# The first head of a batch writes its products straight into the tile of sums

**Profile.** One profiled execution on the slowest core, in us unless ns is written; L12 is line 12 of the kernel. 1 busy time (PEld: TensorE's weight loads), 2 busy tenths in 40 slices (PEclk: granted clock), 3 DMA queues, 4 the chain that ended last, 5 costly groups with the idle time before them and its releaser, 6 DMA issues.

```text
span 2878.6 us, 50878 instructions
## 1 busy us (share of the span) xinstructions
PE 2768.2 (96%) x20202; PEld 2594.5 (90%) x20202; DVE 2278.7 (79%) x3471; ACT 1463.3 (51%) x1883; POOL 1376.1 (48%) x1049
## 2 busy tenths in 40 slices
PE   6999999999999999999999999999999999998896
PEld 5899989998999899998999899999999899987675
DVE  6777798778978898878887897888877888776554
ACT  3455445553555355544555355535554455566561
POOL 4344533544345524653354534553465335447663
PEclk9999999999999999999999999999999999999998
DMA  2556030102112111202111210211110201156675
GB/s 112 204 192 223 13 99 23 32 25 96 37 27 70 56 56 45 73 11 98 38 32 54 96 37 27 70 52 57 34 45 11 97 23 32 55 173 219 211 241 210
DMA packets 96338, 238.04 MB, mean 83 GB/s; under 512 B 19704, under 2 KB 24386, under 8 KB 96102
## 3 DMA queue, kind: packets, MB, share of 16 engines
q1 hardware_dynamic: 87014, 217.84, 23.1%
q0 software_dynamic: 9088, 16.94, 1.7%
HBM read 131.23 MB, written 105.30 MB: 82 GB/s over the span
## 4 chain that ended last, share of the span: by engine, by line
PE 75%; DVE 10%; ACT 4%; issue 4%; POOL 4%; another core or an unknown queue 2%; DMA 1%; SPq 0%; POOLq 0%; DVEq 0%; ACTq 0%
PE PV L748 49%; PE ST L748 13%; PE MX L748 12%; ACT h L1215 1%; DVE rt L1569 1%; DVE E L1564 1%; DVE ul L1523 1%; ACT xr L1215 1%; DVE E L1565 1%; POOL acc L635 1%; POOL rt L628 1%; ACT Eh L1215 0%; DVE mcol L1599 0%; DVE E L1541 0%
## 5 line engine op out<-in xcount | busy, mean ns | idle before, releaser
L635 POOL TENSOR_TENSOR acc<-acc,tmp 128x256 f32<-128x256 f32 x512 | 803.9, 1570 | 1202.0 <-DVE tmp L1614 1200.0
L1215 ACT ACTIVATE Eh<-ST 128x1024 fp32r<-128x1024 f32 x512 | 525.2, 1026 | 736.2 <-PE ST L748 736.2
L1599 DVE TENSOR_REDUCE mcol<-MX 128x1 fp32r<-128x1024 f32 x512 | 625.5, 1222 | 241.5 <-PE MX L748 240.8
L748 PE MATMUL PV<-vh,Eh 128*128 128x258 f32 x4096 | 766.5, 289 | 0.0
L748 PE MATMUL PV<-vh,El 128*128 128x258 f32 x4096 | 746.2, 284 | 0.0
L748 PE MATMUL PV<-vl,Eh 128*128 128x256 f32 x4096 | 736.3, 281 | 4.4 <-DVE vl L1594 4.4
L748 PEld LDWEIGHTS PV<-vh,Eh 128*128 128x128 f32 x4096 | 631.6, 190 | 50.8 <-issue 6.7
L1604 DVE TENSOR_TENSOR El<-E,Eh 128x1024 fp32r<-128x1024 f32 x512 | 643.2, 1256 | 0.4
L748 PEld LDWEIGHTS PV<-vl,Eh 128*128 128x128 f32 x4096 | 597.9, 189 | 6.1 <-DVE vl L1594 6.1
L748 PEld LDWEIGHTS PV<-vh,El 128*128 128x128 f32 x4096 | 597.0, 190 | 0.0
L1215 ACT ACTIVATE E<-ST 128x1024 f32<-128x1024 f32 x512 | 521.5, 1019 | 0.0
(11 more groups left out here) (270 smaller groups left out, 3343.4 us busy)
## 6 DMA issues: line engine op xcount, KB each, us to landing
rows<-xr SPq DMA_DIRECT2D x68, 520.0 KB, 6.4
stk<-rt SPq DMA_DIRECT2D x64, 512.0 KB, 2.8
kst<-stk SPq DMA_DIRECT2D x192, 128.0 KB
qst<-stk SPq DMA_DIRECT2D x192, 128.0 KB
wt<-wall SPq DMA_DIRECT2D x39, 514.0 KB
wt<-wall SPq DMA_DIRECT2D x39, 512.5 KB
xrow<-rows SPq DMA_DIRECT2D x39, 260.0 KB
xr<-in_x_dram SPq DMA_DIRECT2D x8, 512.0 KB, 3.3
```

The source lines that it names most:

```text
L635: nc.gpsimd.tensor_tensor(acc[:, ic, :], acc[:, ic, :], tmp[:, p, :], ALU.add).then_inc(s_acc, 1)
L748: return nc.tensor.matmul(o, w, m, start=start, stop=stop)
L1215: return nc.scalar.activation(o, i, func, **kw)
L1599: nc.vector.tensor_reduce(mcol[:, k % 2, p:p + 1], MX[:, :], AX, ALU.max).then_inc(s_red, 1)
```

**Starting point.**

| what | us |
|---|---|
| time, median of three | 2858.82 |
| span of the profiled execution | 2878.6 |
| PE busy | 2768.2 (96%) |
| VectorE (DVE) busy | 2278.7 (79%) |
| ScalarE (ACT) busy | 1463.3 (51%) |
| GpSimd (POOL) busy | 1376.1 (48%) |
| adding into acc, GpSimd, 512 times | 803.9, 1.57 each |
| products into tmp, VectorE, 512 times | 247.8, 0.484 each |

**Task.**

```python
q, k, v = (split_heads(conv2d(inp, w...)) for w in (wq, wk, wv))   # 8 heads of 32
q = q * cos + rotate_every_two(q) * sin                            # k likewise
attn = softmax(einsum('bhid,bhjd->bhij', q, k) * SCALE)
attn = einsum('bhij,hg->bgij', attn, mix)
out = einsum('bhij,bhjd->bhid', attn, v)
o = conv2d(out, wo) + bo
a, g = split(o, 2, axis=1)
x = x + a * sigmoid(g)
...
```

**Modification.** In the first head of each batch (the first 4 of 32 units) `normalise` writes its product into `acc` itself in place of `tmp`, and GpSimd makes no addition. `acc` is therefore never cleared: the memset of each batch boundary and the one at the start are gone. VectorE's wait for the transposes of the batch before stays, and moves from the place of the memset to just ahead of the first product of the batch. The counts of the semaphores follow: `sums(i)` is the number of additions among the first i products.

```diff
+def sums(i):
+
+    b, rest = divmod(i, 2 * UNITS)
+    return b * (2 * UNITS - 2 * QC) + max(rest - 2 * QC, 0)
...
             def add(n, k, p):
                 ic = k % QC * 2 + p
-                wait(pool, s_nrm, 2 * n + p + 3)
-                wait(pool, s_acc, 2 * n + p + 2)
+                wait(pool, s_nrm, 2 * n + p + 1)
+                wait(pool, s_acc, 2 + sums(2 * n + p))
                 nc.gpsimd.tensor_tensor(acc[:, ic, :], acc[:, ic, :], tmp[:, p, :], ALU.add).then_inc(s_acc, 1)
...
                     for p in range(2):
-                        add(n0 + k, k, p)
+                        if k >= QC or n0 % UNITS > 0:
+                            add(n0 + k, k, p)
...
             def out_transpose(n, hf):
                 if hf == 0:
-                    wait(pe, s_acc, (n + 1) * 2 * UNITS + 2)
+                    wait(pe, s_acc, 2 + sums((n + 1) * 2 * UNITS))
...
                     if jc == 0:
-                        wait(pe, s_nrm, 2 * n + p + 1)
+                        wait(pe, s_nrm, 2 * n + p - 1)
...
                 wait(dve, s_rl, 2 * n + p + 1)
-                wait(dve, s_acc, 2 * n + p + 1)
-                stt(tmp[:, p, :].rearrange("p (g d) -> p g d", d=DH), PV[p][:, 0:INNER].rearrange("p (g d) -> p g d", d=DH),
+                if n % UNITS < QC:
+                    to = acc[:, k % QC * 2 + p, :]
+                else:
+                    wait(dve, s_acc, 2 + sums(max(2 * n + p - 1, 0)))
+                    to = tmp[:, p, :]
+                stt(to.rearrange("p (g d) -> p g d", d=DH), PV[p][:, 0:INNER].rearrange("p (g d) -> p g d", d=DH),
                     rl[:, p:p + 1], m, ALU.mult, ALU.mult).then_inc(s_nrm, 1)
...
-            def clear(n):
+            def emptied(n):
                 wait(dve, s_tr, n * 4 + 4)
-                nc.vector.memset(acc[:, :, :], 0.0)
...
                 rotate(b, 2)
-                if prev is not None:
-                    clear(prev)
                 rot_lo(b, 1)
...
                 exp_lo(n, 0, 1)
+                if prev is not None:
+                    emptied(prev)
...
             dve.wait_ge(s_xin, 1)
-            nc.vector.memset(acc[:, :, :], 0.0).then_inc(s_nrm, 2)
             dve.wait_ge(t_col, 1)
```

More of the change, by code:

```diff
@@ L906, in last_transpose @@
                 if r == 0:
-                    wait(pe, s_acc, B * 2 * UNITS + 2)
+                    wait(pe, s_acc, 2 + sums(B * 2 * UNITS))
                 else:
```

**Predicted.** The prediction took TensorE to set the pace; additions and the start memset counted nothing, 7 boundaries x 0.3 us gave a gain of 2.1 us. Likeliest 2856.6 us, between 2850.5 and 2860; chance 0.73 of within 0.2%.

**After the run.** The kernel needs nearly the same time, 0.19% less.

The changed kernel takes 2855.21 us (median of 12 runs) beside 2860.01 us of the kernel before in the same comparison: a ratio of 0.9981, 95% interval 0.9972 to 0.999. That is about 5.4 us less (2860.01 x 0.0019; the interval is 2.9 to 8.0 us), and 4.8 us by the medians, where 2.1 us were forecast. One of the 12 runs took 9956.34 us at a mean granted clock of 0.407 and is left out of the ratio as a slow run.

What follows compares the result with a forecast made beforehand.

Steps and rivals of the forecast that it cites:

- the additions are worth nothing: Attention units: removing 128 of GpSimd's 512 additions, about 201 us, gains nothing directly, since TensorE waits for none of them there.
- the memset at the start: Eighth memset, at the kernel's start: worth nothing, since VectorE still idles 0.21 us for TensorE after the small copies behind it.
- a boundary does not gain the whole memset: Batch boundary: of the 1.76 us memset VectorE's chain gains about 0.35 us, because the sums need ScalarE's copy into `vt`.
- one wait of TensorE, 0.3 us for `xg`: Batch boundary: the shorter VectorE chain just ends this wait of TensorE, 7 boundaries x 0.3 = 2.1 us in all.
- the waits behind it stay: Batch boundary: TensorE's later waits for `vt` (0.4 us), `mcol` (0.4) and `vl` (0.5) remain, after VectorE idled for TensorE or ScalarE.
- The strongest way to the other side: Each boundary: VectorE's operations shift against GpSimd's rotation, costing 0.5 us on the way to `xg`, 7 x 0.5 = 3.5 us, near 2862.3 us.

**Why the prediction was right in direction and too small.**

The main cause of the gain is the memset of `acc` that left VectorE's chain at the seven batch boundaries. With the memset put back alone and the additions still missing, the distance between two boundaries (from the first transposes of `acc` behind one batch to those behind the next) went from 311.03 back to 311.79 us (311.84 before the change); with the additions put back and no memset it stayed at 311.05. The changed kernel saves about 0.78 us at a boundary, less at the fourth of the seven, in all about 4.8 us; the timed runs give about 5.4 us, with an interval of 2.9 to 8.0.

The measured 2855.21 us lie only 1.4 us from the forecast 2856.6, and that is in part luck: the forecast gain was 2.1 us, less than half of the measured one, but it was counted from 2858.82 us, the median of three runs, and the kernel before measured 2860.01 beside the changed one.

**Right: the additions are worth nothing.** The forecast gave their removal no price, because GpSimd idles before them. 96.2 us of them put back changed the boundary distance by 0.02 us. The forecast counted 128 of them, but four units of two halves in eight batches are 64; nothing hung on that.

**Borne out by the trace, but not tested alone: the memset at the start is worth nothing.** The forecast held that VectorE would only idle in its place. It does: 1.27 us ahead of the small copies behind the memset, and 0.94 us behind them where it had been 0.21, each time for TensorE. That hangs on TensorE being late there: with the boundary memset put back the first of these idle times was only 0.26 us.

**Right in the mechanism, with a mis-sized piece: a boundary does not gain the whole memset.** The forecast held VectorE's chain to a gain of 0.35 us, because the sums in `vt` that follow wait for a copy of ScalarE. Those moved by 0.25 us. But the chain gained 0.75 us by the next step: the first operation of the gate of the batch before, which had run beside GpSimd's part of the rotation for 1.16 us, took 0.64. VectorE's shuffle, which GpSimd's part follows, came 0.74 us sooner, and so did the end of that part. Of the memset's 1.76 us another 0.92 us was paid back at once: the low part of the rotation behind it took 1.54 us beside GpSimd where it had taken 0.62. The Trainium skill, page "SBUF — State Buffer", section "Who interferes with whom", says that a VectorE operation with two inputs in SBUF and a GpSimd one that reads SBUF exclude each other, and that the second to start waits until the first is done; it counts the one-input tensor_scalar among those that can collide. The trace agrees at the gate's step: it ended 0.28 us (before) and 0.29 us (after) behind GpSimd's operation, wherever that ended. It does not agree in the order at one place: before the change, by the records, the low part started 0.58 us after an addition of GpSimd and still took only 0.62 us, and it was the addition that took longer, 2.35 us where the next one took 1.29.

**Wrong: that one wait of TensorE, 0.3 us for `xg`, is the price of the memset, and that the waits behind it stay because VectorE had idled in between.** (`xg` is the gated result of the batch before.) At the first boundary the transposes of `xg` started 0.47 us sooner, and the wait for the first maxima behind them fell from 1.15 to 0.91 us, another 0.24. The waits for `vt` and `vl` did stay, but at that boundary they began about 0.8 us sooner. The idle times of about 0.8 us that VectorE shows on the way are waits for ScalarE's copies into `vt`, and ScalarE's copy itself waits for VectorE's turn (6.81 us idle, ended by VectorE). They are links of the same chain, not slack. So the 0.75 us was handed on to the maxima of the first units, which TensorE starts 38.47 us after the first boundary in place of 39.22, and still waits for. With the memset moved behind `xg` there was no wait for `xg`, and yet 312.15 us between boundaries, more than with the memset at its old place. A second memset at the old place added 2.19 us per boundary and 15.5 us to the kernel (2876.1 beside 2860.61 us), nearly its own time with the hand-over: VectorE's chain, not TensorE's full-looking stretch, sets this part of the batch.

The forecast took its waits from the second boundary alone, and that hid this. TensorE's granted clock averaged 0.72 of full speed there from 692 to 698 us, partly at the lower of its two levels, 1.2 GHz, and its slower products filled the wait of 1.15 us for the first maxima that the first, third and fifth boundary show.

**The strongest way to the other side happened in part.** The forecast feared that steps of VectorE would shift against GpSimd's part of the rotation and cost 0.5 us at each boundary. One did, by 0.92 us, but another shift gave back 0.52, and the first was paid out of the memset's time.

**Not explained by the change:** the two profiled spans differ by 22.1 us; 16.8 of these lie in the expert stage (352.3 and 335.5 us), and the timed runs do not show them.

**What to carry to other kernels.**

The price of an operation on a nearly full engine is not the one wait of the busiest engine that it feeds: follow the chain to the last wait in that part, and ask of each idle time on the way what its releaser was itself waiting for. Where a stage repeats, read the waits at several repeats: at the one read here a fall of the clock had hidden the longest. An operation's length is also not its price when two engines get in each other's way: here a 1.76 us memset was worth 0.78 us at one place, 1.1 us some 20 us later, and a second copy of it 2.19 us. Where a stage ends in a fixed milestone, the distance between two milestones resolves half a microsecond that runs of 2860 us, a few microseconds apart, cannot.

**What the runs showed of the hardware that was not expected.**

TensorE's granted clock fell to half, from 2.4 to 1.2 GHz, for 3.4 us at a few places, and what this cost depended on the place. Kernel after, busy time by stretch (columns: length, then PE, PEld, DVE, ACT, POOL busy, granted clock, DMA share, GB/s):

```profile
1950.00:1955.60 5.60, 4.27 (x30) 3.35 (x29) 4.87 (x7) 4.40 (x5) 0.00 (x0) 1.00 0.80 229
1955.60:1959.00 3.40, 3.40 (x16) 3.21 (x15) 1.19 (x2) 1.51 (x3) 0.00 (x0) 0.50 0.04 8
```

TensorE had idled 1.33 of the 5.6 us ahead of the fall. Here, in the units, where TensorE sets the pace, the batch took 311.00 us (boundary 6 to 7) beside 309.28 of a like batch without the fall (1 to 2): 1.7 us, all that half the clock takes from 3.4 us. Kernel with two memsets in a row at each boundary, fifth boundary:

```profile
1616.00:1620.00 4.00, 2.07 (x10) 1.42 (x9) 3.90 (x7) 2.05 (x5) 0.68 (x1) 1.00 0.32 124
1620.00:1624.00 4.00, 4.00 (x13) 3.14 (x12) 3.83 (x6) 0.63 (x1) 1.87 (x2) 0.57 0.04 11
```

The clock fell right behind a wait of TensorE of 1.9 us, and cost nothing: with the fall this batch took 314.03 us, 2.19 more than in the kernel before, and one without it, from boundary 1 to 2 (312.27 and 310.06 us), 2.21 more. The kernel before shows the same at its second boundary: 311.89 us with the fall, 311.84 in the next batch without one. A fall of the clock was free where another engine set the pace, which is a second sign that VectorE does so at the boundary.
